# Three-bank exponentials with spread denominators, one shared branch, and 512-column products in the experts' second layer

### What is the reference?

```python
# layer 0: per image, 8 heads of 32 channels over N = 2304 points
attn = softmax(einsum('bhdi,bhdj->bhij', q, k) * SCALE)
out = einsum('bhdj,bhij->bhdi', v, attn)
x = x + conv1x1(out + dwconv3x3(v), w_proj, b_proj)
# layer 1: attention of each token to its 24 neighbours, then the experts
t = t + windowed_attention(layernorm(t))
idx = argmax(softmax(h @ gate_w + gate_b))        # h = layernorm(t), T = 9216 tokens
pos = cumsum(one_hot(idx))[idx] - 1               # place among the expert's tokens
buf[idx, pos] = h                                 # kept where pos < C = 1440
y = relu(buf @ w1 + b1) @ w2 + b2                 # per expert, 256 -> 1024 -> 256
t = t + y[idx, pos] * prob * kept
```

### Which lines change?

In the attention every exponential takes three banks, nine score tiles are made ahead, the direct sums of denominators and the sums of the added tiles stand between the groups of products (those of the added tiles in the next chunk, with the sums held twice), and the copy of a chunk's output moves from VectorE to ScalarE. The five blocks of the rare path stand under one branch, all experts are unrolled, and blocks end without GpSimd's drain. Each row carries its token's number (264 columns instead of 256), so that the experts scatter their rows in token order, with GpSimd; the putting together loads contiguous rows. The results are zeroed in the token stage. The two layers' weights of an expert share one buffer and are loaded apart. In the second layer the high tile is multiplied with both halves of the weights in one product of 512 columns, and VectorE adds the two halves.

```diff
-        SIZES = (1, 2, 3)
-        AHEAD = 7
-        ORDER = "SSSSSPSSSSSSSPP"
-        DIRECT = 4
+        SIZES = (3,)
+        AHEAD = 9
+        ORDER = "SSSSSSPPSSSSSSPD"
+        GROUPS = NT // ORDER.count("P")
+        DIRECT = (8, 11, 14, 17)
         ACCS = 2
...
-                for step in range(6):
+                for at in range(ACCS, len(ADDED)):
+                    add_probs(b, cb, at)
+                    if cb and at == ACCS + RECIPROCAL_AT - 1:
+                        invert(b, cb - 1)
+                for step in range(TAPS):
                     convolve(b, cb, step)
-                dve.wait_ge(pv_done, 7 + (n + 1) * NT)
-                dve.wait_ge(o_stored[i], 1 + (b * (CPB // 2) + cb // 2) * 16)
-                nc.vector.tensor_copy(o_sb[:, i, 0:w], ps_o[:, 0:w]).then_inc(raw_done, 1)
-                for step in range(6, TAPS):
-                    convolve(b, cb, step)
-                dve.wait_ge(den_mm, 1 + n + 1)
-                dve.wait_ge(scaled, 1 + n)
-                nc.vector.reciprocal(rden[:, 0:w], ps_d[:, 0:w]).then_inc(den_done, 1)
+                if cb == CPB - 1:
+                    invert(b, cb)
...
+            def copy_output(b, cb):
+                g, c, i, w = where(cb)
+                act.wait_ge(pv_done, 7 + (b * CPB + cb + 1) * NT)
+                act.wait_ge(o_stored[i], 1 + (b * (CPB // 2) + cb // 2) * 16)
+                nc.scalar.activation(o_sb[:, i, 0:w], ps_o[:, 0:w], ACT.Identity).then_inc(raw_done, 1)
+
+            def one_batch(b, final):
                 for cb in range(CPB):
-                    exponentials(b, cb, range(OPS))
+                    exponentials(b, cb, range(COPY_AT, OPS))
+                    if cb < CPB - 1:
+                        exponentials(b, cb + 1, range(COPY_AT))
+                    elif not final:
+                        exponentials(b + 1, 0, range(COPY_AT))
+                    copy_output(b, cb)
...
-            def denominators(b, cb):
+            def direct(b, cb, kt):
                 w, n = where(cb)[3], b * CPB + cb
-                pe.wait_ge(den_done, 1 + n)
-                for kt in range(ADDED, NT):
-                    for h in range(HG):
-                        last = nc.tensor.matmul(ps_d[h * HD:(h + 1) * HD, 0:w], ones[:], probs[:, kt % RING * HG + h, 0:w],
-                                                start=(kt == ADDED), stop=False)
+                if kt == DIRECT[0]:
+                    pe.wait_ge(den_done, 1 + n)
+                for h in range(HG):
+                    last = nc.tensor.matmul(ps_d[h * HD:(h + 1) * HD, 0:w], ones[:], probs[:, kt % RING * HG + h, 0:w],
+                                            start=(kt == DIRECT[0]), stop=False)
                 last.then_inc(direct_mm, 1)
-                pe.wait_ge(add_done, 1 + ADDS + (n + 1) * ADDS)
-                for a in range(ACCS):
-                    for h in range(HG):
-                        last = nc.tensor.matmul(ps_d[h * HD:(h + 1) * HD, 0:w], ones[:], sums[:, a, h, 0:w],
-                                                start=False, stop=(a == ACCS - 1))
-                last.then_inc(den_mm, 1)
+
+            def summed(b, cb, acc):
+                w, n = where(cb)[3], b * CPB + cb
+                pe.wait_ge(add_done, 1 + ADDS + n * ADDS + ADDS - ACCS + acc + 1)
+                for h in range(HG):
+                    last = nc.tensor.matmul(ps_d[h * HD:(h + 1) * HD, 0:w], ones[:], sums[:, cb % 2, acc, h, 0:w],
+                                            start=False, stop=(acc == ACCS - 1))
+                if acc == ACCS - 1:
+                    last.then_inc(den_mm, 1)
+
+            def denominators(b, cb, group):
+                kt = (group + 1) * (NT // GROUPS) - 1
+                if kt in DIRECT:
+                    direct(b, cb, kt)
+                elif cb:
+                    summed(b, cb - 1, group)
+                if group == GROUPS - 1 and cb == CPB - 1:
+                    for acc in range(ACCS):
+                        summed(b, cb, acc)
...
-        FILLS = 18
-        FILLS_EACH = 2
+        FILLS = 30
+        FILLS_EACH = 3
...
+                sp.dma_start(results[1 + n * W:1 + (n + 1) * W].rearrange("(p r) n -> p (r n)", p=P),
+                             zeros[:, 0:SUB * CH]).then_inc(results_zeroed, 16)
...
+                last = nc.vector.tensor_copy(xn2[:, n % RING, :, CH:CH + 1].rearrange("p j a -> p (j a)"), ids[:, tiles(n)])
...
+    near = nc.values_load(near_only[0:1, 0:1], min_val=0, max_val=1)
+    with nc.If(1 - near):
...
+            project_again(nc, attn, ap["x"], ap["w_proj"], ap["bp_row"], ap["eye"], ap["w_key"], near_only, t2, xn_tok, xn_ch, key_ch)
...
+                scatter_tokens(nc, xn2, to_slot, slots, near_only)
...
+            def load_w1(expert, e):
                 one = bass.ds(expert, 1)
-                sp.dma_start(w1_in_sb[:], w1[one].rearrange("a (k p) f -> p (a k) f", p=P)).then_inc(w1_in, 16)
-                sp.dma_start(w2_in_sb[:], w2[one].rearrange("a (f p) c -> p (a f) c", p=P)).then_inc(w2_in, 16)
+                sp.dma_start(w1_in_sb, w1[one].rearrange("a (k p) f -> p (a k) f", p=P)).then_inc(w1_in, 16)
                 sp.dma_start(b1_sb[:, e], b1_cols[one].rearrange("a p f -> p (a f)")).then_inc(b_in[e], 16)
                 sp.dma_start(b2_sb[:, e], b2[one].rearrange("a c -> (a c)").partition_broadcast(P)).then_inc(b_in[e], 16)
 
+            def load_w2(expert):
+                sp.wait_ge(w1_split, expert + 1)
+                sp.dma_start(w2_in_sb, w2[bass.ds(expert, 1)].rearrange("a (f p) c -> p (a f) c", p=P)).then_inc(w2_in, 16)
+
             def two_experts(it, last):
...
-                    sp.dma_start(rows_out[bass.ds(n, 1)].rearrange("a r s c -> r (a s) c"), y[:, i]).then_inc(stored[i], 16)
-                    if j % RT == 0 and not (last and e == 1):
-                        sp.wait_ge(w1_split, expert + 1)
-                        sp.wait_ge(w2_split, expert + 1)
-                        load_weights(expert + 1, 1 - e)
+                    if j % RT == 1 and not (last and e == 1):
+                        load_w2(expert + 1)
...
+                    for s in range(S):
+                        pool.wait_ge(y_done, 3 + n * S + s + 1)
+                        pool.indirect_dma_start(results[:], bass.IndirectOffsetOnAxis(ap=ids[:, i, s:s + 1], axis=0), y[:, i, s], None
+                                                ).then_inc(stored[i], 16)
...
-                        nc.vector.tensor_tensor(y[:, i, s], ps_y[s % 2][0:R, 0:CH], b2_sb[0:R, e], ALU.add).then_inc(y_done, 1)
-                        if s == S - 1 and not final and j % RT == RT - 1:
-                            split_w2(expert + 1)
+                        nc.vector.tensor_tensor(nought[:], ps_y[s % 2][0:R, 0:CH], b2_sb[0:R, e], ALU.add).then_inc(y_half, 1)
+                        dve.wait_ge(y_half, n * S + s + 1)
+                        nc.vector.tensor_tensor(y[:, i, s], ps_y[s % 2][0:R, CH:2 * CH], nought[:], ALU.add).then_inc(y_done, 1)
...
-                            for a, b in PARTS:
-                                step = nc.tensor.matmul(ps_y[s % 2][0:R, 0:CH], hid[:, a, f, s * R:(s + 1) * R], w2_sb[:, b, f],
-                                                        start=(f == 0 and (a, b) == PARTS[0]),
-                                                        stop=(f == FT - 1 and (a, b) == PARTS[-1]))
+                            wide = (ps_y[s % 2][0:R, 0:2 * CH], hid[:, HI, f, s * R:(s + 1) * R], w2_sb[:, e, :, f])
+                            narrow = (ps_y[s % 2][0:R, 0:CH], hid[:, LO, f, s * R:(s + 1) * R], w2_sb[:, e, HI, f])
+                            for operands in (narrow, wide) if f else (wide, narrow):
+                                step = nc.tensor.matmul(*operands, start=(f == 0 and operands is wide), stop=(f == FT - 1 and operands is wide))
...
-            with sp.Fori(0, B) as b:
-                for c in range(NC):
-                    sp.wait_ge(img_done, 1 + KT + (b * NC + c + 1) * KT)
-                    sp.dma_start(out[bass.ds(b, 1), :, c * W:(c + 1) * W].rearrange("a (k p) n -> p (a k) n", p=P), img[:, c % 2]
-                                 ).then_inc(stored[c % 2], 16)
+            for n in range(CHUNKS):
+                slot = n % SLOTS
+                sp.wait_ge(rows_used, 1 + n)
+                sp.dma_start(rows[:, slot], tokens[n:n + 1].rearrange("a (j p) c -> p (a j) c", p=P)).then_inc(rows_in[slot], 16)
             for i in range(2):
                 sp.wait_ge(stored[i], 1 + CHUNKS // 2 * 16)
-
-        @block.gpsimd
-        def _(pool):
-            for n in range(CHUNKS):
-                if n >= SLOTS:
-                    pool.wait_ge(rows_used, n - SLOTS + 1)
-                for j in range(SUB):
-                    at = n * SUB + j
-                    pool.indirect_dma_start(rows[:, n % SLOTS, j], None, results[:],
```

(132 more changed lines are left out.)

832 lines of the change are left out of this document (379 added, 453 removed).

### Where does the old version spend its time?

The page is one execution under the profiler, slowest core; times in us unless marked ns, Lnnn a source line. Parts: engine busy times, 40 slices in busy tenths (PEclk is TensorE's granted clock), DMA queues, the critical chain, the costliest instruction groups (busy, mean ns, idle before and its releaser), DMA issues. The chain is left out here.

```text
span 3027.6 us, 51756 instructions
## 1 busy us (share of the span) xinstructions
PE 2729.9 (90%) x17369; PEld 1680.7 (56%) x17369; DVE 2276.2 (75%) x3083; ACT 1665.0 (55%) x2320; POOL 483.1 (16%) x317
## 2 busy tenths in 40 slices
PE   6887999999999999999999995999974989899973
PEld 6774444444444444444444443666653888888862
DVE  7654899988999889998999993667763666666753
ACT  4556778777777777787877771434420212222212
POOL 2332111101111101111111111112340000000026
PEclk9998999999999999999999997989976999999985
DMA  6985422412314223142331105523312222222226
GB/s 232 304 298 173 97 61 62 96 42 63 75 47 97 66 61 85 41 104 54 72 85 41 41 21 173 174 76 101 88 58 66 71 62 70 70 70 69 69 80 197
DMA packets 181130, 288.48 MB, mean 95 GB/s; under 512 B 19624, under 2 KB 157296, under 8 KB 176752
## 3 DMA queue, kind: packets, MB, share of 16 engines
q1 hardware_dynamic: 173936, 266.02, 32.3%
q0 software_dynamic: 6912, 18.88, 2.0%
HBM read 166.50 MB, written 108.92 MB: 91 GB/s over the span
## 5 line engine op out<-in xcount | busy, mean ns | idle before, releaser
L745 ACT ACTIVATE aprobs<-ass 128x960 f32<-128x960 f32 (+5 forms) x1440 | 1223.5, 957 | 342.8 <-PE ass L787 342.8
L676 DVE TENSOR_TENSOR asums<-asums,aprobs 128x1920 f32<-128x1920 f32 (+1 forms) x400 | 831.6, 2148 | 0.1
L2354 ACT ACTIVATE erelu<-eph,eb 128x480 f32<-128x480 f32 x192 | 127.1, 662 | 522.1 <-PE eph L2439 489.4
L801 PE MATMUL aso<-aprobs,v_first 128*32 128x480 f32 (+1 forms) x2880 | 328.8, 559 | 0.0
L801 PE MATMUL aso<-aprobs,av 128*32 128x480 f32 (+1 forms) x2880 | 328.1, 558 | 0.0
L621 POOL TENSOR_TENSOR ao<-ao,arden 128x480 f32<-128x480 f32 (+1 forms) x40 | 100.9, 2523 | 1343.3 <-DVE arden L712 1343.3
L2452 PE MATMUL epy<-ew,ehid 128*120 128x256 f32 x2304 | 284.7, 285 | 12.2 <-DVE ey L2398 11.8
L2452 PEld LDWEIGHTS epy<-ew,ehid 128*120 128x120 f32 x2304 | 278.9, 186 | 14.2 <-DVE ey L2398 13.4
L2439 PE MATMUL eph<-ext,ew 128*128 128x480 f32 x1152 | 256.6, 382 | 10.3 <-DVE ew L2368 6.2
L787 PE MATMUL ass<-q_first,k_first 128*128 128x480 f32 (+1 forms) x864 | 228.4, 395 | 19.2 <-issue 15.4
L2439 PEld LDWEIGHTS eph<-ext,ew 128*128 128x128 f32 x1152 | 216.3, 190 | 43.9 <-issue 10.9
(11 more groups left out here) (202 smaller groups left out, 3112.1 us busy)
## 6 DMA issues: line engine op xcount, KB each, us to landing
ew_in<-w SPq DMA_DIRECT2D x16, 1024.0 KB, 9.5
slots<-fzeros SPq DMA_DIRECT2D x18, 640.0 KB, 6.9
ex<-slots SPq DMA_DIRECT2D x24, 480.0 KB, 6.0
results<-ey SPq DMA_DIRECT2D x24, 480.0 KB, 3.9
cx<-x SPq DMA_DIRECT2D x12, 768.0 KB, 7.5
qh<-chi SPq DMA_DIRECT2D x24, 384.0 KB, 3.2
kh<-chi SPq DMA_DIRECT2D x24, 384.0 KB, 3.8
ql<-clo SPq DMA_DIRECT2D x24, 384.0 KB, 4.3
```

The lines of the kernel that those rows point to most:

```text
L676: nc.vector.tensor_tensor(sums[:, acc, :, 0:w], first, probs[:, slot:slot + HG, 0:w], ALU.add).then_inc(add_done, 1)
L745: nc.scalar.activation(probs[:, slot:slot + end - t, 0:w], ps_s[:, t % BANKS:t % BANKS + end - t, 0:w], ACT.Exp, scale=SCALE).then_inc(exp ...
L801: last = nc.tensor.matmul(ps_o[h * HD:(h + 1) * HD, 0:w], v_sb[g][:, kt, h * HD:(h + 1) * HD], probs[:, kt % RING * HG + h, 0:w], start=(k ...
L2354: nc.scalar.activation(relu[:, f % 2], ps_h[f % 4][:, 0:RW], ACT.Relu, bias=b1_sb[:, e, f:f + 1]).then_inc(relu_done, 1)
```

### How long did it take before?

| what | value |
|---|---|
| time, median of 3 runs | 3025.55 us (3021.41 to 3035.45) |
| time of the profiled execution | 3029.37 us |
| its span | 3027.6 us |
| PE, DVE, ACT, POOL busy | 2729.9, 2276.2, 1665.0, 483.1 us |
| first 300 us: PE busy, DMA share, rate | 231.94 us, 0.76, 254 GB/s |
| 480 to 1940 us (attention): PE, DVE, ACT busy, granted clock | 1416.21, 1264.68, 1090.39 us, 0.99 |
| 2030 to 2350 us (most of the token stage): PE busy, DMA share, rate | 253.11 us, 0.28, 83 GB/s |
| 2390 to 2920 us (experts): PE, DVE busy, granted clock | 488.40, 364.73 us, 0.97 |

### Did it help?

The edit saved 3.0% of the run time.

The changed kernel took 2936.2 us (median of four runs, 2933.77 to 2943.19), the kernel before 3028.72 us beside it: a ratio of 0.9699, with a 95% interval from 0.9669 to 0.9729. The time is 92.5 us shorter and lies inside the range, 51 us above the forecast of 2885.

The account below looks back on a forecast made before the run. The prediction took TensorE, busy almost without a gap but stalled on score banks, to bound the attention. It summed 3025.55 - 55 - 30 - 8 - 22 - 34 + 8 = 2885 us, range 2815 to 2945.

Parts of the forecast that it names:

- Attention, forecast 55 us: Attention: three-bank evictions and denominators spread through the chunk and off its end remove stalls; 55 us gained.
- the size of the stalls: Attention: a score product takes 0.274 us against 0.223 in the experts; 0.05 us of stall over 2880 scores, some 145 us.
- The 41 us that the forecast set for a chunk: Attention: 24 three-bank exponentials of 1.39 us, 33 us a chunk, stay under the chunk's 41 us.
- The second step: Attention: scores stall on banks ScalarE has not freed; three-bank evictions and denominators off the chunk's end remove stalls, 55 us.
- The forecast's way to a slower result: Attention: three-bank evictions lock TensorE and ScalarE in step, 4 us more in each of 40 chunks: 3100 us; slower 0.03.
- The passage to the experts, forecast 30 us less 8 for more zeros: Token stage to experts: one branch cuts TensorE's 46.5 us wait to 16, 30 us gained; zeros and longer rows lose 8.
- The 8 us for the zeros: Token stage: 10 MB of zeros and longer rows load its DMA; 8 us lost.
- Experts, forecast 30 us: Experts: 8 us gained from one wide and one narrow product, 22 us from row loads apart from the weights.
- The term for the row loads: Experts: row loads queued behind the weights cost 31.7 us; with the loads apart some 22 us of it goes.
- The wide product's 8 us: Experts: one wide and one narrow product take 0.361 us where three narrow took 0.371; 8 us over 768 triples.
- the fixed cost of a product: Experts: from 0.124 us for 256 columns and 0.223 for 480, a product of 512 columns should cost 0.237 us.
- Putting together, forecast 34 us: Last stage: contiguous loads replace 72 gathers and move 19 MB at 254 GB/s, 108 us down to 74; 34 us gained.

### Why was the prediction right in its direction and 51 us too low?

The kernel became 92.5 us faster (3028.7 to 2936.2 us), where 140 were forecast. Four stages add up to it: the attention with its evened-out order (34.5 us), the putting together with contiguous loads (28.9), the shorter passage to the experts (18.6) and the experts (11.0). All four gains were forecast too large, and in the attention the cause was another than the one named; that the time still lies within the forecast's 2815 to 2945 us, 9 us below the upper end, is owed to the width of that range.

**Attention, forecast 55 us, measured 34.5.** Two steps failed. The first is the size of the stalls. The forecast took the difference between 0.274 us of busy time for a score product and 0.223 us for an equal product in the experts as stalls, 145 us in all. From start to start the steps from one score to the next summed to 594.6 us before and 559.8 after, so that 35 us were stalls that the change removed. Most of the rest of the 0.05 us belongs to the switches between scores and the products with the values, which last as long as before: the second score of a run starts 0.32 us after the first in both kernels. The Trainium skill says why busy time misleads here: Perfetto Trace Analysis, section Tensor Engine Instruction (MATMUL, LD_WEIGHTS), states that the end of a product is computed from its size and not observed. The trace agrees: in the changed kernel, where no such wait is left, most scores start 0.22 us apart, while their busy time still gives 0.263 us each (151.4 us for 576). The 41 us that the forecast set for a chunk were 39.9 in the trace, for one of 480 queries; its exponentials, 33 us, still fit.

The second step is the cause. The forecast named exponentials of three banks and the denominators' way off the chunk's end. With three banks, runs of six scores and nine scores ahead, but the denominators left at the end of a chunk, the kernel became 76 us slower (3104.8 us); with the old sizes of one, two and three banks and all else as changed it took 2927.8 us, not slower than with three. Nor did leaving the chunk's end save time by itself: all steps that have to do with denominators took as long inside the chunk as at its end (418.7 and 418.9 us, with the switches from values to scores). What counts is where the denominator step, eight products of 0.8 us in all, stands. A group of the attention, of which there are 240, has two runs of six scores, one followed by two key tiles' products with the values and one by a single tile's. The step fills the second, so that each half lasts 3.24 us and ScalarE has finished its 2.74 us of exponentials when the banks are wanted. Moved to the other half, by one change of the order string, the step left the short half at 2.44 us, the fourth score waited for its bank again, and the kernel took 3062.0 us, 126 more. The forecast's way to a slower result, TensorE and ScalarE locked in step by three-bank exponentials, was thus real with uneven halves; whether the old sizes would wait less in the same uneven order, no run shows.

**The passage to the experts, forecast 30 us less 8 for more zeros, measured 18.6.** The mechanism was right and the term too large: TensorE's wait fell from 46.5 to 26.9 us, not to 16, as 18 of the 46.5 us were rows of the token stage still being scattered by GpSimd, one every 1.26 us, which the change leaves. Only the 22.9 us from the last of them to the first load could go, and 3.4 are left. Of the 19.5 us, 6.0 came from leaving out GpSimd's drain at the end of blocks, which the forecast did not count: with the drains put back at every block's end the gap was 9.4 us and the kernel 16 us slower (2952.6 us). The other 13.5 us, as a remainder, are put down to the one branch that now stands over the five rarely used blocks, where each had its own. The 8 us for the zeros did not come: the token stage without its last wait took 418.8 us, 417.9 before, and in the runs that followed from 413 to 421, with more zeros or without.

**Experts, forecast 30 us, measured 11.0.** This is the largest miss beside the attention. The term for the row loads was right and too small: they no longer wait behind the weights (31.7 us to 0.3), and the first layer with the transposes behind it took 37 us less, where 22 were forecast. The second layer took 26 us more, where 8 less were forecast. The wide product's 8 us did not come: an undisturbed tile takes 11.25 us with it and 11.28 without. The step that failed is the fixed cost of a product, read from busy times that held stalls; from start to start a product of 256 columns took 0.117 us and one of 512 0.232 us, so that a product costs what its columns cost. The Trainium skill (TensorE: Matmul & The Clock Gate, section Back-to-back issue gap) gives an isolated gap of N/2.4 ns and 2.5 ns more, 216 ns for 512 columns and 109 for 256; by it, as an estimate, one wide and one narrow product would save 2.5 ns of 328. The trace agrees that next to nothing is saved, and lies 7% above those figures. For a stream of products with their weight loads the same section of the Trainium skill gives about 131 ns at 512 columns; the 232 ns measured here are far above it, and they decide.

The forecast also left out VectorE. The splits of the next expert's weights, 3.5 us each, now both stand ahead of a tile's first result, in two tiles of three, where one did before; and each result takes two adds instead of one. TensorE waits for the first result 15 times, 34.9 us, where it waited 7 times, 11.8 us. With the splits moved behind the last result the kernel took 2907.9 us, 28 less. With three narrow products and one add it took 2921.5 us, 15 less, and the experts 10.5 less: the product of 512 columns, with the second add that it needs, is a loss here.

**Putting together, forecast 34 us, measured 28.9.** The mechanism was right. The row loads moved from gathers of one per 1.26 us to plain transfers, the rate from the stage's first product on rose from 197 to 275 GB/s, above the 254 assumed, and the stage is now held by its stores: ScalarE waits 38.4 us for them, and they are 72% of the chain of work that ended last in this stage. The term, from 108 us to 74, was taken from a window that began in the experts' last products; from its own first product the stage fell from 93.2 to 64.3 us. No run isolates it; it rests on the two traces.

### What carries over to other kernels?

Where two engines hand banks to each other, look at each half of the repeating group: filler work in the half that is shorter than the other engine's turn removes a wait, the same work in the long half leaves it. Count products by their columns, from start to start and not by busy time, before merging two into one; then ask what the merged result costs the engine that reads it. Place an engine's side work (splits for the next weights) behind the results on which another engine waits.

### What was not expected of the hardware?

- GpSimd's drain at a block's end cost 7.7 us behind the experts' 96 scatters and 6.0 us behind the token stage, and 16 us in all. In the kernel before, whose experts have no work for GpSimd, the passage behind the experts took 1.2 us with its drain. That the indirect transfers make the drain long is likely from this, but no run isolates it.
- Products of 256, 480 and 512 columns started 0.117, 0.218 and 0.232 us apart with different weights each: 0.45 to 0.46 ns a column and no fixed part that could be seen.
- Moving one step of 0.8 us within a group of 6.5 us changed the kernel by 126 us, as each of 240 groups became 0.55 us longer.
